# Turning back the rows of every fourth head by four transposes instead of four float32 products with a 36-column constant

## The chip, the cores and the metric

The kernel runs on one core of one Trainium2 chip. The metric is the device time of one execution in microseconds (us). The core's engines run side by side and are tied by semaphores: TensorE (PE in the profile; its weight loads are PEld), VectorE (DVE), ScalarE (ACT), GpSimd (POOL) and SyncE (SP), which issues transfers.

## The reference

Four ranges (batch entries) of 512 tokens with 128 channels go through two layers. Each layer is a cross attention to 77 context rows with 16 heads of 8 channels, followed by a feed-forward part: in layer 0 a gated one with rounded (fake-quantised) activations and weights, in layer 1 eight experts that are all computed and summed.

```python
def _L1_xattn_ref(x, context, context_mask, Wq, Wk, Wv, Wo):
    q = (x @ Wq).reshape(B, N, HEADS, hd).transpose(0, 2, 1, 3)
    k = (context @ Wk).reshape(B, M, HEADS, hd).transpose(0, 2, 1, 3)
    v = (context @ Wv).reshape(B, M, HEADS, hd).transpose(0, 2, 1, 3)
    scores = jnp.einsum('bhid,bhjd->bhij', q, k) * scale
    scores = jnp.where(context_mask[:, None, None, :], scores, max_neg)
    attn = jax.nn.softmax(scores, axis=-1)
    out = jnp.einsum('bhij,bhjd->bhid', attn, v)
    out = out.transpose(0, 2, 1, 3).reshape(B, N, DIM)
    return out @ Wo
...
    x = x + _L0_xattn_ref(_layernorm(x, axis=-1), ctx_768, ...)
    x = x + _L0_ffn_ref(_layernorm(x, axis=-1), ...)
    x = x + _L1_xattn_ref(_layernorm(x, axis=-1), ctx_768, mask_BxS2_bf1, ...)
    x = x + _L1_ffn_ref(_layernorm(x, axis=-1), ...)
```

Layer 0's attention is the same with biases and without a mask.

## The kernel before

All data stays on the chip between the stages. A unit `u` is one range in one layer, so there are eight: ranges 0 to 3 in layer 0 and 0 to 3 in layer 1. Within a layer the work of the four ranges is interleaved, and in layer 1 it is interleaved with the experts' products as well. The order is written out by hand: the table `ORDERS` holds one list of jobs for each engine and layer, and each engine walks its list strictly in order. A job is named `job.range`, or `job.range.part`; in TensorE's lists the digits behind `@` are the PSUM banks that the job writes. Before a job takes a bank, TensorE waits until the last owner's reader has freed it (`freed`, L893 to L897; `one_bank`, `score_banks`).

The jobs of one range's attention, in the order in which they depend on one another:

- `xt`, `q`: transposes of the normalised input and the query product.
- `tok`: scores by token, from which VectorE takes row maxima (L700); `max`: transposes of these maxima (L1051).
- `key.b.0` to `key.b.2`: scores again, with keys as rows and 512 tokens as columns, in three chunks of the 4 x 78 key rows. Each chunk writes four banks, a bank for each of the four row groups (L991 to L1001). ScalarE then takes the exponential of two banks at a time (L504, two instructions for each chunk), and each of the two frees its two banks.
- `pva`, `pvb`: the weighted values. Chunks 0 and 1 hold the first three heads of each group of four and give `ova`, chunk 2 holds the fourth head and gives `ovb` (L1009, L1017; copied by ScalarE at L516 and L523). In both, a row group of 32 partitions holds the heads' 8 channels and, in further rows, the sums of the exponentials; columns are the 512 tokens. In `ovb` only 9 of each 32 rows are used: 8 channels and one sum.
- `on`: the rows are turned back, so that tokens are rows again. `ova` takes four transposes of 128 x 128 into one bank (L1030). `ovb` takes, for each of four blocks of 128 tokens, a float32 product with the constant `fold` into a second bank (L1034). `fold` has 128 rows and 36 columns, 0 and 1, that pick the 4 x 8 channels and the 4 sums out of the 128 rows. The last of these products raises `on_put`.
- VectorE's part of `on` waits for `on_put`, takes reciprocals of the sums in both banks (L711, L712), multiplies (L718, L720) and raises `o_normed`, which frees both banks.
- `ot`, `wo`: four transposes of the result (L950), copied by ScalarE (L535), and the output product (L1045), which VectorE adds to `x` (L727) before it takes the statistics of the next normalisation.

In layer 1, `w1` and `w2` are the experts' products with three float32r products of 512 columns each (L1099 to L1101 and L1110 to L1112), ScalarE applies GELU twice (L573, L574), and VectorE takes the rest (L782).

TensorE's list puts behind the eight `on` jobs: in layer 0 `key.1.1`, `key.2.1`, `pva.3` and `wqt.1` (a weight's transposes, then `wo.2`, `ot.3`); in layer 1 `key.1.1`, `w2.2`, `key.3.0` and `w1.34`. Jobs named in the table `FILL` put products of a matrix of ones (L891) ahead of some jobs.

Of the kernel before, what the change touches and what calls it, by code (L numbers as in the profile page):

```python
# [11 lines left out]
ALU = mybir.AluOpType  # L12
# [4 lines left out]
NT = S // 128  # L17
M, MP = 77, 78
C = 96
H, HD = 16, 8  # L20


R, HR4 = 4, 4
# [21 lines left out]
H_DVE = [n for n in range(3 * B) if n not in H_POOL]  # L45
LN_EPS = 1e-5
EPS32 = float(np.finfo(np.float32).eps)
FOLD = R * HD + R
CW = 128 + HR4 + 1 + 2 + FOLD
LEAD = B * MP + D  # L50


# [89 lines left out]
def build(nc, a, out):  # L142
    with ExitStack() as ctx:
        def sb(name, shape, dt=F32):
            return ctx.enter_context(nc.sbuf_tensor(name, shape, dt))
# [19 lines left out]
        cst = sb("cst", [128, CW])  # L165
        ident = cst[:, 0:128]
        kmask = cst[:, 128:128 + HR4]
        sel = cst[:, 128 + HR4:129 + HR4]
        bq = cst[:, 129 + HR4:131 + HR4]

        fold = cst[:, 131 + HR4:131 + HR4 + FOLD]
        unread = sb("unread", [1, 2])
        magic = sb("magic", [128, 1])
        magicp = sb("magicp", [128, 1])
# [21 lines left out]
        p = sb("p", [PR, NC, R, S])  # L196
# [16 lines left out]
        sg = tbuf[:, 2 * S:6 * S].rearrange("p (n c) -> p n c", n=4)  # L213
        hq = tbuf[:, :].bitcast(BF16).rearrange("p (b n c) -> p b n c", b=B, n=3)
        rda = sb("rda", [128, NT * R, 3])
        rdb = sb("rdb", [128, NT, R])

        wgu = sb("wgu", [128, 6, D])
        wg0, wu0 = wgu[:, 0:3, :], wgu[:, 3:6, :]
# [50 lines left out]
        def bank_of(job, L, b, part=0, i=0):  # L270
            return banks[:, at[job, L, b, part][i], :]
# [343 lines left out]
        def _(dve):  # L615
            link_n = [0]

            def link(ins):

                link_n[0] += 1  # L620
                ins.then_inc(q["dve_self"], 1)
                dve.wait_ge(q["dve_self"], link_n[0])
# [69 lines left out]
            def attention(L):  # L692
                for job, b, j in order(L, "DVE"):
# [12 lines left out]
                                                       ALU.add, ALU.subtract).then_inc(q["q_lo"], 1)  # L706
                    if job == "on":
                        oa = bank_of("on", L, b).rearrange("p (n w) -> p n w", w=32)
                        ob = bank_of("on", L, b, 0, 1)[:, 0:FOLD * NT].rearrange("p (t w) -> p t w", t=NT)
                        dve.wait_ge(q["on_put"], u + 1)  # L710
                        nc.vector.reciprocal(rda[:, :, :], oa[:, :, 24:27])  # L711
                        link(nc.vector.reciprocal(rdb[:, :, :], ob[:, :, R * HD:FOLD]))  # L712
                        if u >= 1:
                            dve.wait_ge(q["ot_put"], u)
                        if u == B:
                            dve.wait_ge(q["d_put"], B)
                        w = on.rearrange("p t (g w) -> p (t g) w", w=32)
                        nc.vector.tensor_tensor(w[:, :, 0:24].rearrange("p n (h d) -> p n h d", d=HD), oa[:, :, 0:24].rearrange("p n (h d) -> p n h d", d=HD),  # L718
                                                rda[:, :, :].unsqueeze(3).broadcast_to([128, NT * R, 3, HD]), ALU.mult)
                        nc.vector.tensor_tensor(on.rearrange("p t (g w) -> p t g w", w=32)[:, :, :, 24:32], ob[:, :, 0:R * HD].rearrange("p t (h d) -> p t h d", d=HD),  # L720
                                                rdb[:, :, :].unsqueeze(3).broadcast_to([128, NT, R, HD]), ALU.mult).then_inc(q["o_normed"], 1)
                    if job == "wo":
                        dve.wait_ge(q["att_put"], u + 1)
                        if L == 0:
# [137 lines left out]
            for n in range(3 * B):  # L862
                b, i3 = divmod(n, 3)
                w = IT[i3]
# [16 lines left out]
        def _(pe):  # L881
# [71 lines left out]
            def attention(L):  # L953
                for job, b, j in order(L, "PE"):
# [71 lines left out]
                    if job == "on":  # L1026
                        bank = one_bank("on", L, b, "o_normed", u + 1)
                        pe.wait_ge(q["ova_copied"], u + 1)
                        for t in range(NT):
                            nc.tensor.transpose(bank[:, 128 * t:128 * t + 128], ova[:, 128 * t:128 * t + 128], ident)  # L1030
                        bank = one_bank("on", L, b, "o_normed", u + 1, 1)
                        pe.wait_ge(q["ovb_copied"], u + 1)
                        for t in range(NT):
                            ins = mm(bank[:, FOLD * t:FOLD * t + FOLD], ovb[:, 128 * t:128 * t + 128], fold, start=True, stop=True)  # L1034
                        ins.then_inc(q["on_put"], 1)
                    if job == "ot":
                        bank = one_bank("ot", L, b, "ot_copied", u + 1)
# [113 lines left out]
def shape_constants():  # L1151
    cst = np.zeros((128, CW), np.float32)
    cst[:, 0:128] = np.eye(128)
    d = np.arange(128)
    cst[:, 128:128 + HR4] = (d // HD % HR4)[:, None] == np.arange(HR4)[None]
    cst[d % 32 == MASKROW, 128 + HR4] = -NEG
    for r in range(R):
        for i in range(HD):
            cst[32 * r + i, 131 + HR4 + HD * r + i] = 1.0
        cst[32 * r + HD, 131 + HR4 + R * HD + r] = 1.0  # L1160

    vmask = np.zeros((PR, NC, R, 32), np.float32)
    for c, (lo, w) in enumerate(CHUNKS):
        head, pos = np.divmod(lo + np.arange(w), MP)
        for h in range(HR4):
            here = (head == h) & (pos < M)
            vals, sums = (HD * h, 24 + h) if c < 2 else (0, HD)
            if (c < 2) == (h < 3):
                vmask[0:w, c, :, vals:vals + HD] += here[:, None, None]
                vmask[0:w, c, :, sums] += here[:, None]  # L1170

    kmo = np.zeros((128, KR + 128), np.float32)
    for h in range(HR4):
        for s in range(2):
            kmo[d % 32 == 2 * h + s, MP * h:MP * h + M] = -1.0
    kmo[d % 32 == MASKROW, KR:] = 1.0
    return cst, vmask.reshape(PR, NC * D), kmo
# [48 lines left out]
```

## Time and profile before

| | us |
|---|---|
| median of three runs | 294.57 (294.12 to 296.31) |
| the profiled execution's own time | 294.16 |
| its span, first to last instruction | 292.4 |
| TensorE busy (matmuls, weight loads) | 265.2 (91%), 191.4 (65%) |
| VectorE, ScalarE, GpSimd busy | 204.6, 203.9, 101.9 |
| mean granted TensorE clock | 0.985 of full speed |

Times inside the execution are read from the span's start. A row of the timeline gives the start, the length, the engine and line, the operation with its tiles and shapes, a count of merged instructions and, in brackets, how long the engine idled before it and what released it. Matmuls are pipelined: one may start while the last is still marked busy, so distances between starts say more than lengths. The rest of the span is spent around the first and last instruction, 1.8 us.

### The profile page before, as it was taken

What the parts mean: (1) busy time and instruction counts of PE and PEld (TensorE: products, weight loads), DVE (VectorE), ACT (ScalarE), POOL (GpSimd) and SP (SyncE); (2) the same over time, 40 slices, a digit from 0 to 9 for tenths busy, and PEclk for the clock granted to TensorE, in tenths of its full rate; (3) what the DMA queues carried; (4) which work ended last, traced back from release to release, by engine and by line L of the source; (5) the groups of instructions that cost most, each with busy time, mean ns of one, the idle gap of its engine ahead of it and who ended that gap; (6) DMA issues with size and microseconds to landing.
All of it is one profiled execution on the core that took longest, in us unless ns stands there. A gap on an engine that the chain in (4) does not pass through costs nothing.

```text
span 292.4 us, 5817 instructions
## 1 busy us (share of the span) xinstructions
PE 265.2 (91%) x2103; PEld 191.4 (65%) x2107; DVE 204.6 (70%) x535; ACT 203.9 (70%) x303; POOL 101.9 (35%) x119
## 2 busy tenths in 40 slices
PE   8998989999989537779899999999999999999993
PEld 7875454765677326656555687776778578788872
DVE  3997776935896887799836787591548357745764
ACT  5736765298439738222677958898999987957991
POOL 3892995079940400210211000550202702107180
PEclk9999999999999897999999999999999999999998
DMA  7636000000000000000000000000010000010001
GB/s 229 173 109 185 3 2 1 2 2 2 0 1 2 0 0 0 2 0 3 2 1 2 0 2 0 2 0 3 0 38 1 0 2 0 0 39 0 0 1 72
DMA packets 4573, 6.47 MB, mean 22 GB/s; under 512 B 1181, under 2 KB 2898, under 8 KB 4546
## 3 DMA queue, kind: packets, MB, share of 16 engines
q1 hardware_dynamic: 3426, 3.47, 4.0%
q0 software_dynamic: 848, 2.35, 2.7%
q8 instruction: 17, 0.28, 0.4%
q10 hardware_dynamic: 272, 0.28, 0.3%
q14 instruction: 10, 0.08, 0.1%
HBM read 5.06 MB, written 1.05 MB: 21 GB/s over the span
## 4 chain that ended last, share of the span: by engine, by line
PE 52%; DVE 6%; ACT 2%; issue 1%; POOL 1%; DVEq 0%; POOLq 0%
PE ps L1110 6%; PE ps L1099 6%; PE ps L1112 5%; PE ps L1100 5%; PE ps L1101 5%; PE ps L1111 5%; PE ps L1009 3%; PE ps L991 2%; PE ps L950 2%; PE ps L971 1%; PE ps L1017 1%; PE ps L1045 1%; PE ps L1088 1%; PE ps L1034 1%; DVE mxr L700 1%
## 5 line engine op out<-in xcount | busy, mean ns | idle before, releaser
L782 DVE TENSOR_TENSOR hhl<-hf,hhl 128x512 fp32r<-128x512 f32 x64 | 42.8, 689 | 27.1 <-ACT hf L574 24.5
L504 ACT ACTIVATE p<-ps 117x1024 f32<-117x1024 f32 (+1 forms) x48 | 46.2, 1021 | 15.2 <-PE ps L1001 15.2
L700 DVE TENSOR_REDUCE mxr<-ps 128x8 f32<-128x616 f32 x64 | 47.6, 793 | 12.6 <-PE ps L981 12.3
L573 ACT ACTIVATE hhl<-ps,b 128x512 fp32r<-128x512 f32 x64 | 46.1, 720 | 10.8 <-PE ps L1112 6.1
L574 ACT ACTIVATE hf<-ps,b 128x512 f32<-128x512 f32 x64 | 46.2, 722 | 0.0
L891 PE MATMUL ps<-ones 128*128 128x128 f32 x230 | 35.9, 303 | 1.8 <-POOL ones L390 1.0
L891 PEld LDWEIGHTS ps<-ones 128*128 128x128 f32 x230 | 32.5, 213 | 7.0 <-issue 3.5
L347 POOL TENSOR_SCALAR veps<-mv 128x4 f32<-128x4 f32 x16 | 5.2, 328 | 80.7 <-DVE mv L630 80.4
L447 POOL TENSOR_TENSOR lq<-ebase,lg 128x32 f32<-128x32 f32 x4 | 22.4, 5588 | 19.0 <-DVE lg L821 18.9
L1110 PE MATMUL ps<-hhl,w2l 128*128 128x512 f32 x64 | 26.8, 418 | 0.0
L1099 PE MATMUL ps<-x1buf,w1l 128*128 128x512 f32 x64 | 26.4, 412 | 0.0
L1112 PE MATMUL ps<-hhl,w2h 128*128 128x512 f32 x64 | 25.3, 395 | 0.0
L1100 PE MATMUL ps<-x1buf,w1h 128*128 128x512 f32 x64 | 25.2, 393 | 0.0
L1101 PE MATMUL ps<-x1buf,w1h 128*128 128x512 f32 x64 | 25.2, 393 | 0.0
L1111 PE MATMUL ps<-hhl,w2h 128*128 128x512 f32 x64 | 25.1, 392 | 0.0
L443 POOL TENSOR_SCALAR s<-s 128x4 f32<-128x4 f32 x4 | 2.2, 548 | 58.9 <-DVE s L813 58.9
L642 DVE TENSOR_SCALAR xn<-x,mv,rstd 128x128 f32<-128x128 f32 x48 | 14.5, 366 | 5.3 <-POOL rstd L348 5.2
L348 POOL TENSOR_TENSOR rstd<-veps,mhalf 128x4 f32<-128x4 f32 x16 | 17.2, 1075 | 1.3
L627 DVE BATCH_NORM_STATS2 stats<-x 128x6 f32<-128x128 f32 x64 | 13.9, 280 | 4.9 <-DMA x<-in_x 4.5
L971 PE MATMUL ps<-kbd,qhi 32*128 32x312 f32 x128 | 13.3, 400 | 4.0 <-DVE mxr L700 2.2
L971 PEld LDWEIGHTS ps<-kbd,qhi 32*128 32x128 f32 x128 | 6.5, 181 | 15.8 <-issue 7.3
L1110 PEld LDWEIGHTS ps<-hhl,w2l 128*128 128x128 f32 x64 | 12.0, 188 | 5.7 <-DVE hhl L782 1.5
(188 smaller groups left out, 569.8 us busy)
## 6 DMA issues: line engine op xcount, KB each, us to landing
x<-in_x SPq DMA_DIRECT2D x4, 256.0 KB, 4.6
w1raw<-in_w POOLq DMA_DIRECT2D x1, 1024.0 KB, 6.3
w2raw<-in_w POOLq DMA_DIRECT2D x1, 1024.0 KB, 6.8
out<-xn SPq DMA_DIRECT2D x4, 256.0 KB, 2.0
ctxw<-in_ctxw SPq DMA_DIRECT2D x1, 280.0 KB, 4.8
kmo<-in_kmo POOLq DMA_DIRECT2D x1, 220.0 KB, 7.2
ctxw<-in_ctxw ACTq DMA_DIRECT2D x1, 192.5 KB, 4.0
wqo<-in_wqo SPq DMA_DIRECT2D x1, 192.0 KB, 4.9
```

The source lines that it names most:

```text
L504: act.activation(p[0:w, j, 2 * half:2 * half + 2, :], pair_of("key", u, j, half)[0:w], ACT.Exp, scale=SCALE).then_inc(q["p_ready"], 1)
L573: act.activation(hh[:, b % HR, :], bank_of("w1", 1, b), ACT.Gelu, bias=b1[:, b % NH:b % NH + 1])
L574: act.activation(hf[:, b % HF, :], bank_of("w1", 1, b), ACT.Gelu, bias=b1[:, b % NH:b % NH + 1]).then_inc(q["gelu_ready"], 1)
L700: nc.vector.tensor_reduce(mxr[:, u % 2, j, 2 * half:2 * half + 2, :], heads[:, :, :, 0:M], AX.X, ALU.max).then_inc(q["tok_maxed"], 1)
L782: nc.vector.tensor_tensor(hl[:, b % HR, :], hf[:, b % HF, :], hh[:, b % HR, :].bitcast(F32), ALU.subtract).then_inc(q["h_lo"], 1)
L891: mm(bank[:, 0:128], ones[:, :], ones[:, :], start=True, stop=True)
L1099: mm(bank, w1l[:, w], xh1[:, i, :], start=True, stop=False)
L1100: mm(bank, w1h[:, w], xl1[:, i, :], start=False, stop=False)
L1101: mm(bank, w1h[:, w], xh1[:, i, :], start=False, stop=True).then_inc(q["w1_put"], 1)
L1110: mm(ysum, w2l[:, w], hh[:, n % HR, :], start=first, stop=False)
L1111: mm(ysum, w2h[:, w], hl[:, n % HR, :], start=False, stop=False)
L1112: mm(ysum, w2h[:, w], hh[:, n % HR, :], start=False, stop=last).then_inc(q["w2_done"], 1)
```

## The change

The second half of `on` becomes the same as its first: four transposes of `ovb` against the identity, 128 columns each, in place of four products with `fold`. The bank that VectorE reads then holds, for each block of 128 tokens, four groups of 32 columns of which 9 are used, in place of 36 packed columns. VectorE's second reciprocal and second product read it with a step of 32 columns. `fold` leaves the table of constants, which shrinks from 171 to 135 columns. The lists of jobs, banks, waits and fill products stay as they are, and every engine's instructions stand in the same order as before.

```diff
-FOLD = R * HD + R
-CW = 128 + HR4 + 1 + 2 + FOLD
+CW = 128 + HR4 + 1 + 2
...
-        fold = cst[:, 131 + HR4:131 + HR4 + FOLD]
...
-        rdb = sb("rdb", [128, NT, R])
+        rdb = sb("rdb", [128, NT * R])
...
                     if job == "on":
                         oa = bank_of("on", L, b).rearrange("p (n w) -> p n w", w=32)
-                        ob = bank_of("on", L, b, 0, 1)[:, 0:FOLD * NT].rearrange("p (t w) -> p t w", t=NT)
+                        ob = bank_of("on", L, b, 0, 1).rearrange("p (n w) -> p n w", w=32)
                         dve.wait_ge(q["on_put"], u + 1)
                         nc.vector.reciprocal(rda[:, :, :], oa[:, :, 24:27])
-                        link(nc.vector.reciprocal(rdb[:, :, :], ob[:, :, R * HD:FOLD]))
+                        link(nc.vector.reciprocal(rdb[:, :], ob[:, :, HD]))
...
-                        nc.vector.tensor_tensor(on.rearrange("p t (g w) -> p t g w", w=32)[:, :, :, 24:32], ob[:, :, 0:R * HD].rearrange("p t (h d) -> p t h d", d=HD),
-                                                rdb[:, :, :].unsqueeze(3).broadcast_to([128, NT, R, HD]), ALU.mult).then_inc(q["o_normed"], 1)
+                        nc.vector.tensor_tensor(w[:, :, 24:32], ob[:, :, 0:HD], rdb[:, :].unsqueeze(2).broadcast_to([128, NT * R, HD]), ALU.mult
+                                                ).then_inc(q["o_normed"], 1)
...
                         pe.wait_ge(q["ovb_copied"], u + 1)
                         for t in range(NT):
-                            ins = mm(bank[:, FOLD * t:FOLD * t + FOLD], ovb[:, 128 * t:128 * t + 128], fold, start=True, stop=True)
+                            ins = nc.tensor.transpose(bank[:, 128 * t:128 * t + 128], ovb[:, 128 * t:128 * t + 128], ident)
                         ins.then_inc(q["on_put"], 1)
...
-    for r in range(R):
-        for i in range(HD):
-            cst[32 * r + i, 131 + HR4 + HD * r + i] = 1.0
-        cst[32 * r + HD, 131 + HR4 + R * HD + r] = 1.0
```

## Rows read from the trace of the kernel before

**Rows 1.** The page's chain that ended last, shares by engine.
```profile
PE 52%; DVE 6%; ACT 2%; issue 1%; POOL 1%; DVEq 0%; POOLq 0%
```
**Rows 2.** Table of stretches: busy (instructions) of PE, PEld, DVE, ACT, POOL; clock; DMA.
```profile
238.00:287.00 49.00, 49.00 (x236) 39.95 (x235) 32.53 (x86) 39.50 (x67) 16.55 (x8) 1.00 0.02 6
```
**Rows 3.** Groups by line, weight loads: busy us, mean ns, idle before.
```profile
L1034 PEld LDWEIGHTS ps<-cst,tbuf 128*128 128x128 f32 x64 | 7.8, 192 | 0.0
```
**Rows 4.** Timeline of TensorE, layer 1, at on.1 and at a lone transpose job.
```profile
170.06 0.60 PE L1030 MATMUL ps<-cst,tbuf 128*128 128x128 f32 x4
170.49 0.98 PE L1034 MATMUL ps<-cst,tbuf 128*128 128x36 f32 x8
171.31 0.47 PE L1110 MATMUL ps<-hhl,w2l 128*128 128x512 f32 x1
...
224.90 0.60 PE L950 MATMUL ps<-cst,xn 128*128 128x128 f32 x4
225.25 0.47 PE L1099 MATMUL ps<-x1buf,w1l 128*128 128x512 f32 x1
```
**Rows 5.** Timeline of TensorE, layer 1, at the gate's products of 16 columns.
```profile
261.35 0.95 PE L1088 MATMUL ps<-gwhl,x1buf 128*128 128x16 f32 x8
262.15 0.48 PE L1099 MATMUL ps<-x1buf,w1l 128*128 128x512 f32 x1
```
**Rows 6.** Timeline of ScalarE, weight loads and VectorE behind on.0, layer 0.
```profile
39.26 1.02 ACT L504 ACTIVATE p<-ps 117x1024 f32<-117x1024 f32 x1 [1.44 <-PE ps L1001]
...
40.61 0.21 PEld L991 LDWEIGHTS ps<-qhi,kbd 32*117 32x117 f32 x4
...
41.74 0.28 DVE L720 TENSOR_TENSOR tbuf<-ps,rdb 128x128 f32<-128x128 f32 x1
...
42.35 0.18 PEld L991 LDWEIGHTS ps<-qhi,kbd 32*78 32x78 f32 x4 [0.96 <-issue]
```
**Rows 7.** Timeline, the same at on.1 of layer 0 and on.0 of layer 1.
```profile
57.97 1.02 ACT L504 ACTIVATE p<-ps 117x1024 f32<-117x1024 f32 x1 [3.83 <-PE ps L1001]
...
59.33 0.21 PEld L991 LDWEIGHTS ps<-qhi,kbd 32*117 32x117 f32 x4
...
149.20 1.02 ACT L504 ACTIVATE p<-ps 117x1024 f32<-117x1024 f32 x1 [0.51 <-PE ps L1001]
...
150.64 0.21 PEld L991 LDWEIGHTS ps<-qhi,kbd 32*117 32x117 f32 x4 [0.20 <-issue]
```
**Rows 8.** Timeline of VectorE, layer 0, scalings and on.3.
```profile
69.40 1.09 DVE L642 TENSOR_SCALAR xn<-x,mv,rstd 128x128 f32<-128x128 f32 x4
...
73.79 2.32 DVE L642 TENSOR_SCALAR xn<-x,mv,rstd 128x128 f32<-128x128 f32 x4
...
77.42 0.46 DVE L711 RECIPROCAL rda<-ps 128x48 f32<-128x48 f32 x1 [0.60 <-PE ps L1034]
```
**Rows 9.** Timeline of ScalarE and weight loads behind on.2, layer 1.
```profile
211.09 0.72 ACT L574 ACTIVATE hf<-ps,b 128x512 f32<-128x512 f32 x1
...
212.30 0.18 PEld L991 LDWEIGHTS ps<-qhi,kbd 32*117 32x117 f32 x4
```
**Rows 10.** Timeline of ScalarE behind on.1 and on.3, layer 1.
```profile
173.67 0.69 ACT L573 ACTIVATE hhl<-ps,b 128x512 fp32r<-128x512 f32 x1 [2.15 <-PE ps L1101]
...
240.20 0.69 ACT L581 ACTIVATE wgu<-ps,b2s 128x512 f32<-128x512 f32 x1 [0.89 <-PE ps L1112]
```
**Rows 11.** Groups by line, VectorE's products of on.
```profile
L718 DVE TENSOR_TENSOR tbuf<-ps,rda 128x384 f32<-128x384 f32 x8 | 4.5, 558 | 0.3
...
L720 DVE TENSOR_TENSOR tbuf<-ps,rdb 128x128 f32<-128x128 f32 x8 | 2.2, 281 | 0.0
```
**Rows 12.** Table of stretches, between the two layers.
```profile
106.00:114.00 8.00, 3.85 (x18) 3.70 (x20) 5.47 (x12) 4.01 (x5) 0.00 (x0) 0.79 0.00 0
```
**Rows 13.** Timeline of ScalarE at the start.
```profile
4.70 0.98 ACT L463 ACTIVATE hbuf<-ctxw 97x936 f32<-97x936 f32 x1 [1.77 <-DMA ctxw<-in_ctxw]
5.62 0.53 ACT L459 ACTIVATE kbd<-ps,cst 128x312 fp32r<-128x312 f32 x1
```

## Prediction

> **What bounds the kernel now.** I read four views, from the whole to the place. First the chain that ended last: half of the span lies on TensorE, a few per cent on each other engine [rows 1]. Then the table of stretches: from 238 to 287 us TensorE is busy in all 49.00 of 49.00 us, while ScalarE has 39.50 and VectorE 32.53, and the granted clock is 1.00 [rows 2]. So a shorter TensorE stretch there should come off the end one for one. Third the groups by line: the products with the constant, L1034, are 64 weight loads for 32 statements, so each float32 product runs as two passes [rows 3]. Last the timeline around each of the eight `on` jobs (`on.0` to `on.3` in layer 0 at 39, 58, 71 and 76 us, in layer 1 at 149, 170, 211 and 237 us), since they stand beside different work: what counts is what TensorE does next, and whether that was ready.
>
> **One job's saving.** In layer 1 `on.1` starts its first four transposes at 170.06, the products at 170.49, and the next product at 171.31: 0.43 + 0.82 = 1.25 us [rows 4]. The change leaves the first four and replaces the 0.82. Four transposes with another 128-column weight load behind them took that 0.43; four with a 512-column product behind them took 225.25 - 224.90 = 0.35 us [rows 4]. So the new job takes 0.43 + 0.35 = 0.78 us, a saving of 1.25 - 0.78 = 0.47; I use 0.46, and 0.82 - 0.44 = 0.38 as its lower bound (as if nothing behind it overlapped).
>
> Why the pass and not the width of 36 columns is what is paid: eight passes of 16 columns (L1088) took 262.15 - 261.35 = 0.80 us, eight of 36 columns 0.82 [rows 4, 5]. A pass costs 0.10 us whichever; the job goes from eight passes to four. Against this stands a rule of the Trainium skill ("TensorE: Matmul & The Clock Gate", "Back-to-back issue gap"): the gap goes by the columns that are streamed, about 60 cycles for up to 64 and 134 for 128. By that page's figures, as an estimate, eight passes of 36 columns would be 0.20 us and four of 128 would be 0.22, and the change would save nothing. This trace does not agree: 16 and 36 columns took the same 0.80 and 0.82 us.
>
> **Place by place.** The saving counts only where nothing else holds the work behind the job.
>
> Layer 0, `on.0`. Behind it comes the score job `key.1.1`, two of whose banks are freed by the first exponential of `key.1.0`. That ran from 39.26 for 1.02 us, so to 40.28; `key.1.1` loaded its weights at 40.61, 0.33 later [rows 6]. Is 0.33 the normal distance from a release to a score job's first load? The next one, `key.1.2`, waited for the normalisation: 41.74 + 0.28 = 42.02, load at 42.35, again 0.33 [rows 6]. So `key.1.1` is already held by the exponential, not by the products, and TensorE will wait where it multiplied. The normalisation itself comes 0.46 earlier and `key.1.2` with it, but its exponentials queue on ScalarE behind those of `key.1.1`. I take 0; the upper end is 0.46.
>
> Layer 0, `on.1`: 57.97 + 1.02 + 0.33 = 59.32, and the load came at 59.33 [rows 7]. 0, upper end 0.46.
>
> Layer 0, `on.2` and `on.3`. Behind them come the value products and a weight transpose, and after `on.3` VectorE is on the path: its reciprocals at 77.42 waited 0.60 us for the products [rows 8], and TensorE then waits for the normalised rows. Both jobs together bring the data up to 0.92 earlier, VectorE can use the 0.60 that it idled, and more only if the scalings ahead of it (L642, from 73.79, right behind `on.2`) move too. They took 2.32 us, where the same four took 1.09 at 69.40, so something other than `on.2` stretched them [rows 8]. Between 0.60 and 0.92 I take 0.70, near the idle time.
>
> Layer 1, `on.0`: 149.20 + 1.02 + 0.33 = 150.55 against a load at 150.64 [rows 7]. 0.09, upper end 0.46.
>
> Layer 1, `on.1`: matrix products of the last layer follow that have all they need, and ScalarE next waits 2.15 us for TensorE at 173.67 [rows 10]. The whole 0.46 (0.38).
>
> Layer 1, `on.2`: the score job behind it shares a bank with a GELU that ended at 211.09 + 0.72 = 211.81; with 0.33 that allows 212.14, and it loaded at 212.30 [rows 9]. 0.16, upper end 0.46.
>
> Layer 1, `on.3`: as `on.1`; ScalarE waits 0.89 us for TensorE at 240.20 [rows 10], so what follows starts earlier with it. 0.46 (0.38).
>
> **Edits that I cost at nothing.** VectorE's two operations on the products' bank keep their sizes (16 reciprocals, 128 products) and only step by 32 columns. The neighbour L718 reads the other bank with that very step: 384 elements took 558 ns against 281 for 128, so (558 - 281) / 256 = 1.1 ns each, no more than the engine spends otherwise [rows 11]. If the step did cost, three of these blocks (`on.0`, `on.2`, `on.3` of layer 0) have TensorE waiting behind them. I bound it from above by the 558 of L718 in place of 281: 0.28 each, 0.8 in all; from below by nothing. The constant is 36 columns narrower, 36 x 4 x 128 bytes or 18 KB less to load. It is first used at 5.62 by ScalarE, which until then copied the context (4.70 + 0.98) [rows 13]: that copy hides the transfer, so 0; without that cover it could be a few tenths. No instruction changes its place and no wait is added.
>
> **The sum.** 0 + 0 + 0.70 + 0.09 + 0.46 + 0.16 + 0.46 = 1.87 us. From the profiled execution's own 294.16 that is 292.3; from the median of 294.57, which lies 0.41 above it, 292.7. I say 292.5. With the lower bounds (0.60 + 2 x 0.38 = 1.36) it is 292.8 to 293.2, with the upper ends in half of the doubtful places (0.92 + 4 x 0.46 = 2.76) 291.4 to 291.8.
>
> **Rivals.**
> *The whole saving arrives.* 8 x 0.46 = 3.68 gives 290.5 to 290.9. For it: TensorE is the chain, and where a job starts earlier the exponentials behind it may too. Against: the three equalities of release plus 0.33 with the load that was seen. Chance 0.20.
>
> *Nothing arrives.* The old eight passes stream 8 x 36 = 288 columns, the new four 4 x 128 = 512. Were columns what is paid, a job would not get shorter, and the time would stay at 294.2 to 294.6; it also stays near there if the freed time turns into waits in every place, or if VectorE's step takes 0.8 of it back. Against: 0.80 and 0.82 for 16 and 36 columns [rows 4, 5]. Chance 0.12. The Trainium skill's rule on the gap ("TensorE: Matmul & The Clock Gate", "Back-to-back issue gap") is this case.
>
> *Slower: the clock.* Ordinary products become transposes. Suppose that transposes keep TensorE's granted clock at its upper level of 2.4 GHz less well than products do. The trace shows a fall where TensorE stood mostly idle, 0.79 granted in 106 to 114 us with 3.85 of 8.00 us busy: 0.21 x 8 = 1.7 us of full clock withheld [rows 12]. One such stretch where TensorE is the bound takes back nearly all of the 1.87; two make it 1.5 us slower than before, and from the third on (3 x 1.7 - 1.87 = 3.2) it is slower by over 1%, about 297.7. Against: from 238 to 287 us, with many transposes in it, the clock stayed at 1.00 [rows 2], and a job's eight transposes last under 1 us between products. The Trainium skill says what would speak for it ("TensorE: Matmul & The Clock Gate", "Part 4: PE-mode transpose"): a transpose does not count as TensorE being busy in the way a product does. Chance 0.08, of which 0.05 over the 1%.
>
> **How the numbers follow.** The forecast has 0.60, with its own range of 291.4 to 293.2. About 1%, 2.9 us, is what a measurement of this kernel can tell from no change, so faster means under 291.6: the whole-saving case (0.20) and the forecast's edge (0.02), 0.22. Slower is 0.05 from the clock. The same is the rest, 0.73. The range reaches from 290.7, the middle of the whole-saving case, to 294.2, the lower edge of the case that nothing arrives: it leaves out some 0.08 below and 0.12 above.
>
> **What the profile after would show.** Each `on` job as eight transposes of one pass: eight weight loads where there were twelve, so 32 loads in L1034's place where there were 64 of 192 ns [rows 3]. A second group of about 0.35 to 0.44 us instead of 0.82. Right about the places: in layer 0 a gap on TensorE of about 0.3 to 0.4 us behind `on.0` and `on.1`, put down to ScalarE's exponentials or to issue, and the 0.60 of VectorE before `on.3`'s reciprocals gone; in layer 1 no new gap behind `on.1` and `on.3`. The distance between the starts of `on.0` in layer 0 and `on.0` in layer 1 shorter by 0.7, and from there to the end by 1.2. Wrong if the gaps are absent (then the whole saving comes), if VectorE's L712 or L720 grow, or if a stretch that had a clock of 1.00 shows less.

## The result and the profile after

The changed kernel takes 293.99 us in the median of 22 runs (292.79 to 296.25), the kernel before 294.92 in 22 runs beside them, 0.93 us more. The ratio of the runs is 0.9961 with an interval of 0.9942 to 0.998: 1.15 us less, between 0.6 and 1.7. The time lies in the range of 290.7 to 294.2 and the gain is under 1%, as forecast. But of the forecast gain of 1.87 us only half (by the medians) to three fifths (by the ratio) arrived.

The profiled execution of the changed kernel is no shorter than the one of before (own time 294.46, span 292.7, mean granted clock 0.983), because single executions of either kernel differ by up to 3.6 us, in good part by when TensorE ran slowly (second experiment). So the two traces are compared place by place.

Groups by line of the changed kernel (busy us, mean ns, idle before); lines have moved up by three (L1034 is L1031, L504 is L501, L718 and L720 are L715 and L717):

```profile
L715 DVE TENSOR_TENSOR tbuf<-ps,rda 128x384 f32<-128x384 f32 x8 | 4.5, 558 | 0.3
L1031 PEld LDWEIGHTS ps<-cst,tbuf 128*128 128x128 f32 x32 | 3.7, 141 | 0.0
...
L717 DVE TENSOR_TENSOR tbuf<-ps,rdb 128x128 f32<-128x128 f32 x8 | 2.2, 281 | 0.0
```

There are 32 weight loads in place of 64 [rows 3], and VectorE's products keep their 558 and 281 ns [rows 11]: the step of 32 columns costs them nothing. Timeline of TensorE at `on.1` of layer 1, changed kernel:

```profile
171.35 0.60 PE L1027 MATMUL ps<-cst,tbuf 128*128 128x128 f32 x4
171.79 0.60 PE L1031 MATMUL ps<-cst,tbuf 128*128 128x128 f32 x4
172.15 0.48 PE L1107 MATMUL ps<-hhl,w2l 128*128 128x512 f32 x1
```

The second group takes 172.15 - 171.79 = 0.36 us in place of 0.82 [rows 4], a saving of 0.46 as forecast. Behind `on.0` of layer 0 (ScalarE and weight loads, changed kernel):

```profile
40.27 1.94 ACT L501 ACTIVATE p<-ps 117x1024 f32<-117x1024 f32 x2 [1.44 <-PE ps L998]
40.54 0.47 PEld L1031 LDWEIGHTS ps<-cst,tbuf 128*128 128x128 f32 x4
41.62 0.21 PEld L988 LDWEIGHTS ps<-qhi,kbd 32*117 32x117 f32 x4 [0.61 <-issue]
```

The first of the two merged exponentials ends near 40.27 + 1.02; with 0.33 that gives the load at 41.62. TensorE now waits where it multiplied [rows 6]. All this is as forecast. Layer 0's `on.2` and `on.3` are not (VectorE and GpSimd, changed kernel):

```profile
74.16 2.44 DVE L639 TENSOR_SCALAR xn<-x,mv,rstd 128x128 f32<-128x128 f32 x4
74.52 1.27 POOL L385 TENSOR_TENSOR w2l<-w2raw,w2h 128x512 fp32r<-128x512 f32 x1
...
77.41 0.46 DVE L708 RECIPROCAL rda<-ps 128x48 f32<-128x48 f32 x1
...
80.38 1.27 POOL L385 TENSOR_TENSOR w1l<-w1raw,w1h 128x512 fp32r<-128x512 f32 x1
80.61 1.07 DVE L685 TENSOR_SCALAR eclip<-eclip 128x2 f32<-128x2 f32 x1
81.71 0.17 DVE L686 RECIPROCAL csc<-eclip 128x2 f32<-128x2 f32 x1
```

The 0.60 us of idle time before the reciprocals is gone [rows 8], but 3 us later an instruction on two columns, L685, takes 1.07 us. It ends at 81.68, GpSimd's subtraction beside it at 81.65. The same pair in the kernel before:

```profile
79.75 1.27 POOL L388 TENSOR_TENSOR w1l<-w1raw,w1h 128x512 fp32r<-128x512 f32 x1
80.61 0.43 DVE L688 TENSOR_SCALAR eclip<-eclip 128x2 f32<-128x2 f32 x1
```

There too it ends (81.04) just behind the subtraction (81.02). In comparing these times, mind that the changed kernel's execution is 0.75 us late at 67.5 us (mostly from its start, see the table): a reciprocal at 77.41 in place of 77.42 is 0.75 early against the work ahead of it, and a subtraction at 80.38 in place of 79.75 is nearly where it was. VectorE became early and ran into GpSimd, which had not moved with it. The second place is `on.3` of layer 1, changed kernel:

```profile
238.69 0.69 DVE L779 TENSOR_TENSOR hhl<-hf,hhl 128x512 fp32r<-128x512 f32 x1 [0.95 <-ACT hf L571]
...
240.22 0.45 DVE L708 RECIPROCAL rda<-ps 128x48 f32<-128x48 f32 x1
240.26 0.69 ACT L578 ACTIVATE wgu<-ps,b2s 128x512 f32<-128x512 f32 x1 [0.45 <-PE ps L1109]
...
241.23 0.40 PE L1109 MATMUL ps<-hhl,w2h 128*128 128x512 f32 x1
241.29 0.28 DVE L717 TENSOR_TENSOR tbuf<-ps,rdb 128x128 f32<-128x128 f32 x1
...
241.62 0.19 PEld L1096 LDWEIGHTS ps<-x1buf,w1l 128*128 128x128 f32 x1 [0.43 <-DVE tbuf L717]
```

The same in the kernel before:

```profile
238.19 0.69 DVE L782 TENSOR_TENSOR hhl<-hf,hhl 128x512 fp32r<-128x512 f32 x1 [0.95 <-ACT hf L574]
...
239.72 0.45 DVE L711 RECIPROCAL rda<-ps 128x48 f32<-128x48 f32 x1
...
240.79 0.28 DVE L720 TENSOR_TENSOR tbuf<-ps,rdb 128x128 f32<-128x128 f32 x1
...
241.16 0.19 PEld L1099 LDWEIGHTS ps<-x1buf,w1l 128*128 128x128 f32 x1
```

This load belongs to `w1.36`, which writes bank 1, one of the two that `on.3` wrote: it waits until VectorE has read them. Before the change it came 0.09 us behind the end of VectorE's product (241.07) and did not wait. ScalarE's next instruction did come earlier with TensorE (its wait shrank from 0.89 us at 240.20 [rows 10] to 0.45 at 240.26). VectorE did not: it follows a GELU of products ahead of `on.3`, for which it waits 0.95 us in both kernels, and turns to `on.3` 1.53 us behind that, in both.

The table gives for stretches between fixed VectorE instructions (named by their time in the kernel before) how many us longer (+) or shorter (-) each profiled execution is than that of before. The kernels are those of the experiments; "unchanged" is the kernel before, profiled again.

| stretch, what lies in it | forecast | unchanged | layer 0 only | layer 1 only | changed | bank | ahead | clear |
|---|---|---|---|---|---|---|---|---|
| 0 to 16.5, start | 0 | +1.22 | +1.16 | +0.52 | +1.00 | +0.13 | +0.43 | +0.23 |
| 36.2 to 67.5, L0 on.0, on.1 | 0 | -0.14 | -0.20 | -0.15 | -0.26 | -0.10 | +0.14 | -0.25 |
| 67.5 to 81.5, L0 on.2, on.3 | -0.70 | 0.00 | -0.14 | 0.00 | -0.15 | -0.14 | -0.76 | -0.76 |
| 81.5 to 121.4, between the layers | 0 | +0.98 | +0.86 | +0.28 | +0.74 | +0.28 | +0.71 | +0.72 |
| 141.8 to 168.0, L1 on.0 | -0.09 | -0.20 | -0.03 | -0.04 | -0.23 | -0.22 | -0.13 | -0.12 |
| 168.0 to 175.2, L1 on.1 | -0.46 | 0.00 | 0.00 | -0.45 | -0.45 | -0.45 | -0.46 | -0.46 |
| 189.8 to 219.6, L1 on.2 | -0.16 | +0.01 | +0.01 | -0.18 | -0.18 | -0.18 | -0.16 | -0.18 |
| 219.6 to 242.1, L1 on.3 | -0.46 | 0.00 | +0.03 | -0.45 | -0.48 | -0.47 | -0.44 | -0.47 |
| 242.1 to 244.2, behind it | 0 | 0.00 | 0.00 | +0.27 | +0.28 | +0.02 | +0.02 | +0.02 |

Read against the unchanged kernel (to take out what any second execution shows), the changed one has -0.12, -0.15, -0.03, -0.45, -0.18, -0.48 and +0.28 at the `on` jobs, -1.13 in all, and two smaller shifts between them (-0.14 at 175 to 190 and +0.18 at 121 to 142 us) that some of the kernels with transposes show and others not; these two stay unexplained. The measured gain is 1.15. Its interval is from 0.6 to 1.7, and the unchanged kernel's second execution moved by up to 0.20 in stretches without a change, so that it is luck that the two sums agree so well; the 0.12 of layer 0's `on.0` and `on.1` and the 0.03 of layer 1's `on.0` are not told from nothing.

### The profile page after: what moved, and what is told of

It is laid out like the page before. It is cut to its first block, busy times and chain, and to the rows that moved or that the text cites. A ratio compares the mean times of both kernels' runs of the same rounds, so it can differ in the third digit from the quotient of the medians.

```text
span 292.7 us, 5757 instructions
## 1 busy us (share of the span) xinstructions
PE 265.0 (91%) x2075; PEld 189.3 (65%) x2075; DVE 205.5 (70%) x535; ACT 203.7 (70%) x303; POOL 101.6 (35%) x119
## 4 chain that ended last, share of the span: by engine, by line
PE 53%; DVE 5%; ACT 2%; issue 2%; POOL 1%; DVEq 0%; POOLq 0%
PE ps L1107 6%; PE ps L1096 6%; PE ps L1109 5%; PE ps L1097 5%; PE ps L1098 5%; PE ps L1108 5%; PE ps L1006 3%; PE ps L988 2%; PE ps L947 2%; PE ps L968 1%; PE ps L1014 1%; PE ps L1042 1%; PE ps L1085 1%; DVE mxr L697 1%; ACT p L501 1%
## 5 line engine op out<-in xcount | busy, mean ns | idle before, releaser
L501 ACT ACTIVATE p<-ps 117x1024 f32<-117x1024 f32 (+1 forms) x48 | 46.2, 1021 | 15.1 <-PE ps L998 15.0
L888 PE MATMUL ps<-ones 128*128 128x128 f32 x230 | 36.8, 308 | 1.5 <-POOL ones L387 1.0
L888 PEld LDWEIGHTS ps<-ones 128*128 128x128 f32 x230 | 33.5, 219 | 6.5 <-issue 2.9
```

Of the source, the lines that this page charges most:

```text
L501: act.activation(p[0:w, j, 2 * half:2 * half + 2, :], pair_of("key", u, j, half)[0:w], ACT.Exp, scale=SCALE).then_inc(q["p_ready"], 1)
L888: mm(bank[:, 0:128], ones[:, :], ones[:, :], start=True, stop=True)
```

## Experiments

**One layer at a time.** Transposes where `TURNED` is true (the other kernel has L == 0 there), products with the constant elsewhere, VectorE's part accordingly; the table of constants keeps its 171 columns.

```diff
+def TURNED(L, b):
+    return L == 1
...
+                            if TURNED(L, b):
+                                ins = nc.tensor.transpose(bank[:, 128 * t:128 * t + 128], ovb[:, 128 * t:128 * t + 128], ident)
+                            else:
+                                ins = mm(bank[:, FOLD * t:FOLD * t + FOLD], ovb[:, 128 * t:128 * t + 128], fold, start=True, stop=True)
```

> Transposes in layer 1's four on jobs only; layer 0 keeps the products with the constant, and the table of constants keeps its 171 columns. Theory (the saving counts place by place): 0.09 + 0.46 + 0.16 + 0.46 = 1.17 us less, ratio 0.996, and in the profile VectorE's work behind on.1 of layer 1 comes 0.45 earlier against the work ahead of it, that behind on.3 0.47. Rival (what the changed kernel lost at the start and between the layers, 0.9 and 0.6 to 1.3 us, comes of the layer-0 part or of the narrower table): neither loss is there now, so this kernel is at least as fast as the full change, 1.2 us or more less than before, and the kernel with layer 0 alone gains nothing.

> Transposes in layer 0's four on jobs only; layer 1 keeps the products with the constant, and the table keeps its 171 columns. Theory (place by place): 0.70 to 0.75 behind on.3, about 0 at on.0 and on.1, so 0.7 us less, ratio 0.9975, with the lower clock stretch ahead of layer 1 between 6 and 14 us long from run to run as in the kernel before. Rival (the shorter layer-0 part lengthens the lower clock stretch between the layers, where TensorE waits): the 0.75 is given back by 0.6 to 1.3 us between 106 and 125 us; ratio 1.000 or above, to 1.002.

Measured: layer 1 alone 0.9973 (0.9946 to 0.9999), layer 0 alone 0.9976 (0.9956 to 0.9997). These intervals are too wide to split 1.15 us. The places are not: layer 1 alone has -0.45, -0.18 and -0.45 at `on.1` to `on.3` and +0.27 behind `on.3`, -0.81 in all; layer 0 alone has -0.14 of the forecast 0.70. So in layer 0 the step failed without any part of layer 1, and the +0.27 comes without any part of layer 0. The rival, that the layer-0 part lowers the clock between the layers, is not needed: the unchanged kernel has +0.98 there.

**The unchanged kernel again, and the wide table.**

```diff
-CW = 128 + HR4 + 1 + 2
+CW = 128 + HR4 + 1 + 2 + 36
```

> The kernel before, unchanged, run once more so that each of its runs lists its mean granted TensorE clock. Theory (where the clock's lower stretches fall varies from run to run of one and the same kernel): ratio 1.000 within 0.002, with single runs from about 294 to 297.5 us, and the mean granted clock of a run falling in step with its time (about 0.985 at 294.1, about 0.97 at 296). Rival (the clock of the kernel before is steady, and the change alone disturbed it): all runs list 0.985 and the spread of times has another cause.

> The changed kernel with its table of constants padded by 36 unread columns, so that its transfer is as large as before (171 columns). Rival (the narrower transfer shifts the start, and costs the 0.9 us by which the changed kernel's first key product came late): that product comes at 4.7 us instead of 5.4, and the time falls by 0.7 to 0.9 against the changed kernel, ratio about 0.993. Theory (the transfer has no part in it): ratio as with the changed kernel, 0.996, and the start varies as in every other run.

Measured: unchanged 0.9994 (0.9967 to 1.0021), wide table 0.9963 (0.9939 to 0.9987) against the changed kernel's 0.9961. No part of the transfer shows, within about 0.9 us by the two intervals. Table of stretches between the layers, the kernel before and then the same kernel's second profile (busy of PE, PEld, DVE, ACT, POOL; granted clock):

```profile
106.00:120.00 14.00, 8.93 (x57) 8.16 (x59) 10.17 (x24) 8.17 (x8) 0.98 (x2) 0.88 0.01 1
```

```profile
106.00:120.00 14.00, 8.94 (x37) 7.63 (x38) 10.72 (x21) 8.10 (x7) 0.00 (x0) 0.63 0.00 1
```

The same program is granted 0.88 or 0.63 of full speed there, that is 1.7 or 5.2 us of the 14 withheld, while TensorE is busy for only 8.9 of them. Over single runs of the unchanged kernel the mean clock goes from 0.986 (293.8 and 294.0 us) through 0.980 (294.4 to 295.9) to 0.970 (296.0), but the slowest run (297.4) has 0.977: the mean clock alone does not tell the time, and where the clock is low may matter as well as for how long. The start varies too (+0.13 to +1.22 in the table). TensorE's first instructions in the kernel before and then in its second profile:

```profile
0.98 3.85 PE L891 MATMUL ps<-ones 128*128 128x128 f32 x20 [0.98 <-POOL ones L390]
```

```profile
0.98 4.63 PE L891 MATMUL ps<-ones 128*128 128x128 f32 x20 [0.98 <-POOL ones L390]
```

In both, the passes start 0.21 us apart at first and 0.11 apart later, and this turn comes at 3.9 us in the one and 6.9 in the other (6.3 in the changed kernel, 4.5 in the one with the bank), though the profile's granted clock reads 1.00 throughout. What the changed kernel's profiled execution lost at the start and between the layers is of the kind and size that the unchanged kernel shows too.

**GpSimd's job and the bank, one at a time, with a control.**

```diff
     (0, "POOL"): """
...
-        w2split.2 w1split.1 w1split.2 wo.1 hclear.0 w2split.3 kmx.0 w1split.3 wo.2 wo.3
+        w2split.2 w1split.1 w1split.2 wo.1 hclear.0 w2split.3 kmx.0 wo.2 wo.3 w1split.3
...
     (1, "PE"): """
...
-        w1.33@0 w2.29 w2.30 on.3@15 w1.34@6 w2.31 w1.35@7 w2.32@0 w1.36@1 w1.37@4 ot.3@5 lg.2@6 w2.33 wo.3@5 w1.38@6 w1.39@7 w2.34 w1.40@1 w2.35 w2.36
+        w1.33@0 w2.29 w2.30 on.3@15 w1.34@6 w2.31 w1.35@7 w2.32@0 w1.36@2 w1.37@4 ot.3@5 lg.2@6 w2.33 wo.3@5 w1.38@6 w1.39@7 w2.34 w1.40@1 w2.35 w2.36
```

> The changed kernel with one job of GpSimd moved: w1split.3 (a cast of 0.61 and a subtraction of 1.27 us) stands behind wo.3 in place of ahead of wo.2. Theory (the 0.7 us saved at layer 0's on.2 and on.3 was given back at once, because VectorE's first small instruction of round.2 ends only when GpSimd's subtraction ends): that instruction (1.07 us in the changed kernel, 0.43 before) falls to below 0.3, VectorE's work behind it comes 0.6 us earlier against its work ahead of on.2, and the time falls by about 0.6 against the changed kernel, ratio about 0.994. Rival (the long instruction is long for a reason of its own, and GpSimd's end beside it is chance): it stays near 1 us, and the ratio stays at 0.996.

> The changed kernel with one PSUM bank changed: w1.36 in layer 1 writes bank 2, idle since key.3.2, in place of bank 1, which VectorE's part of on.3 frees. Theory (of the 0.47 saved at layer 1's on.3, 0.27 was given back because w1.36 waits for that bank, and VectorE, held by ScalarE's GELU, turns to on.3 no sooner than before): the gap of 0.39 between the starts ahead of w1.36 falls to 0.23 and the work behind 244 us comes 0.2 to 0.3 earlier against that ahead of 238, so the time falls by about 0.25, ratio about 0.995. Rival (w1.36 waits for something else, such as its own queue's GELU): the gap moves to the next products and nothing is gained, ratio 0.996.

> Control: the kernel before, products with the constant kept, with both edits (w1split.3 behind wo.3, w1.36 in bank 2). Theory: they help only where the transposes have made TensorE early. The first small instruction of round.2 can lose 0.1 to 0.25 of its 0.43 us, w1.36 does not wait, so 0 to 0.25 us less, ratio 0.999 to 1.000. Rival (GpSimd's job and the bank cost the kernel before as much): 0.9 us less, ratio 0.997.

> The changed kernel with both edits. Theory (the two losses are what separates the measured 1.0 to 1.15 us from the forecast 1.87): 0.6 and 0.25 come on top, so about 2.0 us less than before, ratio about 0.993, and in the profile the distance from layer 0's tok.3 maxima to layer 1's last experts is shorter than in the kernel before by about 1.8 apart from the lower clock stretch between the layers. Rival (what is won is again taken up by the next wait, at the table of scales or at ScalarE's GELU): ratio 0.995 to 0.996 as with the change alone.

Measured: job moved 0.9982 (0.9956 to 1.0007), bank 0.9935 (0.9907 to 0.9962), control with both 1.0057 (1.0031 to 1.0084), changed with both 0.9988 (0.9965 to 1.0011).

The bank: the forecast of the place held. Timeline of the kernel with the bank alone:

```profile
240.07 0.39 PE L1109 MATMUL ps<-hhl,w2h 128*128 128x512 f32 x1
240.07 0.19 PEld L1096 LDWEIGHTS ps<-x1buf,w1l 128*128 128x128 f32 x1
240.13 0.28 DVE L717 TENSOR_TENSOR tbuf<-ps,rdb 128x128 f32<-128x128 f32 x1
240.30 0.39 PE L1096 MATMUL ps<-x1buf,w1l 128*128 128x512 f32 x1
```

`w1.36` starts 0.23 behind the product ahead of it in place of 0.39, before VectorE is done with `on.3`, and +0.28 becomes +0.02. By their times the two kernels are not told apart: the intervals of 0.9935 and 0.9961 overlap.

The moved job: the mechanism was right and the new place wrong, so that the time missed its forecast of 0.994. Timeline of the kernel with that job moved:

```profile
79.70 0.14 DVE L685 TENSOR_SCALAR eclip<-eclip 128x2 f32<-128x2 f32 x1
...
84.30 2.58 DVE L639 TENSOR_SCALAR xn<-x,mv,rstd 128x128 f32<-128x128 f32 x4
...
85.02 1.27 POOL L385 TENSOR_TENSOR w1l<-w1raw,w1h 128x512 fp32r<-128x512 f32 x1
```

L685 fell from 1.07 to 0.14 us and the stretch from 67.5 to 81.5 gained 0.76, the forecast 0.70. But behind `wo.3` the same subtraction meets the scalings of `ln.3`, which take 2.58 us in place of 1.1 with TensorE waiting for them. Over 84 to 94 us, the changed kernel and then the one with the job moved:

```profile
84.00:94.00 10.00, 9.01 (x68) 7.39 (x67) 7.44 (x27) 6.41 (x11) 1.40 (x2) 1.00 0.01 2
```

```profile
84.00:94.00 10.00, 8.00 (x51) 7.07 (x50) 6.56 (x19) 4.67 (x7) 2.14 (x3) 0.83 0.01 2
```

TensorE stood idle longer, and behind that its clock fell: 0.83 in the mean of these 10 us, where it had been 1.00. Both together cost 3.0 us between 81.5 and 92.0 against the kernel before, in the control as well. The control shows two things more: it gained 0.00 at 67.5 to 81.5 and +0.02 at 242.1, so neither edit helps without the transposes. And with both edits on both sides, the transposes are worth 1.0057 - 0.9988 = 0.69%, some 2.0 us, give or take 1 by the two intervals. Over the stretches with a forecast and the one behind them, the pair's two profiled executions differ by 0.76, 0.00, 0.45, 0.19, 0.45 and 0.02 us, 1.87 in all.

**GpSimd's jobs out of the way.** First simply ahead, from `wo.0` on and in GpSimd's idle time before it; then (clear) held back by two waits to where VectorE runs reductions or waits. Both have `w1.36` in bank 2. Of GpSimd's list of layer 0 the end is shown: of the changed kernel, ahead, clear.

```
w2split.1 wo.0 w1split.0 w2split.2 w1split.1 w1split.2 wo.1 hclear.0 w2split.3 kmx.0 w1split.3 wo.2 wo.3
w2split.1 w1split.0 w2split.2 w1split.1 w1split.2 wo.0 kmx.0 w2split.3 w1split.3 wo.1 hclear.0 wo.2 wo.3
w2split.1 w1split.0 w2split.2 wo.0 w1split.1 w1split.2 w2split.3 w1split.3 wo.1 hclear.0 kmx.0 wo.2 wo.3
```

The two waits of the last one:

```diff
                     pool.wait_ge(q["k_split_pool"], 1)
+                    xn_wait(pool, B + 1)
                     mask_rows()
                 if job == "w1split":
+                    if b == 0:
+                        pool.wait_ge(q["tok_maxed"], 2 * NT * (B - 1) + 1)
```

> The changed kernel with w1.36 in bank 2, and GpSimd's independent jobs of layer 0 (the weights' splits and kmx) moved ahead, into its idle 11 us before wo.0 and between wo.0 and wo.1, so that none of them runs beside VectorE's scalings and its table of scales from 74 to 82 us. Theory (GpSimd's subtractions hold VectorE's scalings up, and that swallowed layer 0's share of the gain): the four scalings of ln.1 take 1.1 us in place of 2.4, the first instruction of round.2 0.14 in place of 1.07, on.2 and on.3 keep their 0.7 up to 82 us, so about 0.7 less than with the bank alone: ratio 0.991 to 0.992, and 1.9 less than the control with the same edits and the products kept. Rival (the job behind wo.3 cost 1.5 us by its place, and any other place of these jobs costs as much elsewhere): ratio 0.995 or above.

> Control: the kernel before, products with the constant kept, with the same two edits (w1.36 in bank 2, GpSimd's independent jobs ahead). Theory: the scalings of ln.1 get shorter by 1.2 us here too, but on.3's reciprocals then wait that much longer for TensorE's products (0.60 idle now, 1.5 or more then), so that only the 0.3 us at round.2 is won: 0.3 less, ratio 0.999. Rival (GpSimd's jobs are what costs, in both kernels alike, and the products with the constant are hidden): as much less as in the changed kernel, 0.7 to 1.5, ratio 0.995 to 0.998.

> The changed kernel with w1.36 in bank 2 and GpSimd's independent jobs in stretches in which VectorE runs reductions or waits: two splits from 52 us, held back until the first maxima of tok.3, four between wo.0 and wo.1, and kmx held back until ln.1's scalings are done. Theory (GpSimd's subtractions hold up VectorE's scalings, casts and small products between tiles in SBUF, not its reductions from PSUM): nothing is lost at 50 us (0.55 with the jobs simply ahead), the scalings of ln.1 take 1.1 us, the first instruction of round.2 0.14, layer 0 gains 0.7 between 67 and 82 us, and the whole is 0.5 to 0.7 under the changed kernel with the bank alone: ratio 0.990 to 0.992. Rival (the forecast gain of layer 0 cannot be had without a like loss elsewhere): ratio 0.9935 to 0.995, as with the bank alone or with the jobs ahead.

Measured: ahead 0.9944 (0.9925 to 0.9964, six runs), its control with the products kept 1.0007 (0.9978 to 1.0036), clear 0.9933 (0.9906 to 0.9959). The pair of the jobs ahead tests the forecast without the job behind `wo.3`: same edits on both sides, and 1.0007 - 0.9944 = 0.63%, 1.86 us, against 1.87 forecast. Its two intervals leave about 1 us on either side, so that the figures agree so well is luck; what is shown is that the pair gains more than 0.8 us and that each place with a forecast gains about what was forecast (0.76, 0.05, 0.46, 0.16 and 0.47 us between the pair's profiled executions). Not forecast is a further 0.39 from 36.2 to 67.5 us, of which 0.27 comes from the split at 50 us (below), which costs the control 0.82 us and the changed kernel 0.55. Timeline of VectorE with the jobs ahead, changed kernel and then control:

```profile
74.12 1.11 DVE L639 TENSOR_SCALAR xn<-x,mv,rstd 128x128 f32<-128x128 f32 x4
...
77.36 0.46 DVE L708 RECIPROCAL rda<-ps 128x48 f32<-128x48 f32 x1 [1.42 <-PE ps L1031]
...
80.56 0.14 DVE L685 TENSOR_SCALAR eclip<-eclip 128x2 f32<-128x2 f32 x1
```

```profile
74.37 1.11 DVE L642 TENSOR_SCALAR xn<-x,mv,rstd 128x128 f32<-128x128 f32 x4
...
78.00 0.46 DVE L711 RECIPROCAL rda<-ps 128x48 f32<-128x48 f32 x1 [1.80 <-PE ps L1034]
```

In the control the scalings shrink from 2.32 to 1.11 us just the same, and VectorE then waits 1.80 us for TensorE in place of 0.60: nothing gained, as expected. With the transposes the stretch keeps its 0.76. In absolute time the kernel with the jobs ahead is no better than with the bank alone, because the splits that now run at 50 us hit two small VectorE instructions (0.55 us in this kernel, 0.82 in its control). With the jobs ahead, changed kernel:

```profile
49.57 1.28 POOL L385 TENSOR_TENSOR w1l<-w1raw,w1h 128x512 fp32r<-128x512 f32 x1
50.44 0.47 DVE L742 CAST mx<-mxr 128x64 fp32r<-128x64 f32 x1
...
50.94 0.67 DVE L743 TENSOR_TENSOR mx<-mxr,mx 128x64 f32<-128x64 f32 x1
```

They take 0.20 and 0.23 in the changed kernel with the jobs in their old place. Held back (clear), the jobs cost nothing there, and every place shows about its forecast gain. Its ratio of 0.9933 falls short of the 0.990 to 0.992 expected, and its interval overlaps that of the bank alone: 2.0 us less than before (1.2 to 2.8) is shown, a lead over the bank alone is not.

**Keeping TensorE busy between the layers.** As the last kernel, with products of ones in TensorE's idle 5.3 us.

```diff
-     1, ('nt', 3, 0): 4, ('gate', 0, 0): 12, ('gate', 3, 0): 2, ('gate', 6, 0): 3, ('gate', 10, 0): 4, ('gate', 11, 0): 4},
+     1, ('nt', 3, 0): 4, ('gate', 0, 0): 12, ('gate', 3, 0): 2, ('gate', 6, 0): 3, ('gate', 10, 0): 4, ('gate', 11, 0): 4, ('gate', 12, 0): 16},
...
+            pe.wait_ge(q["silu_ready"], 9)
+            filled(gate_bank[0], 0, "gate", 3 * B)
             pe.wait_ge(q["h_ready"], len(H_DVE))
```

> As the last kernel, and 16 products of ones more behind the last up product of layer 0, in the 5.3 us in which TensorE waits for the second maximum over the whole (104.6 to 109.9 us in the changed kernel). Theory (the lower granted clock between the layers follows that idle stretch, and it is what makes the runs of one kernel differ): the lower stretch between 106 and 120 us is gone or shorter, 0.6 to 1.3 us are won on top, ratio about 0.988, and the runs of this kernel lie closer together. Rival (the clock falls for what went before, or the added products run late and keep the maximum waiting): the ratio is the same as or above the last kernel's, with the lower stretch still there or TensorE's product of the maximum later than 109.9.

Measured: 0.9947 (0.9917 to 0.9977), not below the last kernel's 0.9933. Over 106 to 119 us, without and then with the added products:

```profile
106.00:119.00 13.00, 9.71 (x46) 8.32 (x47) 9.55 (x23) 7.85 (x7) 0.04 (x1) 0.61 0.00 1
```

```profile
106.00:119.00 13.00, 9.77 (x65) 8.37 (x64) 9.34 (x22) 7.62 (x7) 0.70 (x2) 0.87 0.01 1
```

The profiled execution does show a higher clock there and is the shortest of all that were profiled (292.25 us). But the twelve runs fall into five from 292.25 to 292.93 and seven from 294.31 to 295.21: they do not lie closer together. Their mean clock is higher too (0.988 in the mean of the twelve, 0.980 without the products), and two runs at 0.988 took 292.25 and 295.21 us: something other than the mean clock separates them. What the slower ones lose was not seen; whether such products help stays open.

## Why the prediction was right and wrong

- **The cost of a job**: right. 0.36 us for the second group, 0.46 saved, and passes rather than columns are what is paid: the 512 columns of four transposes took less than half of the time of the 288 columns of eight passes. Its reading of the rival rule was not right. The figures that it took from the Trainium skill ("TensorE: Matmul & The Clock Gate", "Back-to-back issue gap") are given there for an isolated matmul, and the section says that in a stream of weight loads and matmuls the two together set the spacing; the trace agrees with that, at 0.10 us for a pass with its weight load. And that 16 and 36 columns took the same 0.80 and 0.82 us [rows 4, 5] does not speak against the rule, which has one figure for both; the four transposes' 0.35 [rows 4] was what spoke for the gain.
- **Edits costed at nothing**: right. VectorE's products kept 281 and 558 ns, and a table as wide as before gave 0.9963 against 0.9961.
- **Layer 0, `on.0` and `on.1`**: right; TensorE waits for the exponential in place of the products. `on.0` of layer 1 gave 0.03 where 0.09 was forecast; the measurement is too coarse for either.
- **Layer 1, `on.1` and `on.2`**: right, 0.45 and 0.18 against 0.46 and 0.16.
- **Layer 0, `on.2` and `on.3`**: wrong, 0.15 of 0.70. The step that failed is "VectorE can use the 0.60 that it idled". The idle time went, but the prediction did not ask what VectorE meets afterwards: an instruction that GpSimd's subtraction holds up until it ends (1.07 us in place of 0.14), and GpSimd's work in that stretch is tied to nothing that the change moves. The clue was in hand. The prediction saw four scalings take 2.32 us in place of 1.09 [rows 8], said that "something other than `on.2` stretched them", and did not look for it on GpSimd. With the jobs out of the way the term measured 0.76.
- **Layer 1, `on.3`**: the saving came (0.48), and 0.28 of it was given back 4 us later. The step that failed is "what follows starts earlier with it": the products that follow use the very bank of `on.3`, which is free only when VectorE, held by ScalarE, has read it. A wait that had 0.09 us of slack before the change had none after it. With another bank the term measured 0.45.
- **The sum**: 1.87 us was what TensorE gave. With both waits taken away on both sides it measured 1.86 (jobs ahead) and 2.0 (job behind `wo.3`), each give or take 1; in the kernel as it stands 0.55 + 0.28 of it went into two new waits, and 1.0 by this working (1.15 measured) was left.
- **The rivals**: the whole saving (3.68) did not come, for the reason given. That nothing arrives is excluded by the interval. The profiled execution did lose 0.7 us between the layers, where the clock is low, but the unchanged kernel's second execution lost 0.98 there, so this does not tell against the transposes. The clock was not lower with them: 0.980 in the mean of the 22 runs, 0.979 in the 12 runs of the unchanged kernel, and from 238 to 287 us it stayed at 1.00.

## What to carry to other kernels

When a wait is removed, follow the engine that became early through its next few instructions, and ask of each what else holds it: a buffer that the earlier work also wrote, or an engine beside it that did not move. An instruction that takes longer than its twin elsewhere can be a wait without a semaphore; look at what the other engines run at its end, since the views of waits do not list it. And when the gain is smaller than the spread of executions, compare traces place by place, with a second profile of the unchanged kernel as the measure of noise, and test a pair of kernels in which the suspected wait is removed from both.

## What the hardware showed

GpSimd can hold up VectorE without a semaphore. Beside GpSimd's subtraction of 128 x 512 (1.27 us) a single VectorE scaling of 128 columns in SBUF (of the four at 74.16) that otherwise takes 0.35 us took 1.43, one of two columns 1.07 in place of 0.14, a cast of 64 columns 0.47 in place of 0.20; VectorE's operations that read PSUM kept their times beside GpSimd's additions (L715 and L717 at 78 us: 0.56 and 0.28). The Trainium skill states this lock ("SBUF — State Buffer", "SBUF: two separate sides"): the two engines share a pair of ports that one instruction holds for its whole length, and VectorE needs it for operations in its two-port modes or with two inputs in SBUF. The traces agree in that the blocked instructions read only SBUF and end within 0.1 us of the end of GpSimd's instruction; that VectorE holds up GpSimd is not shown by these runs. Nor does every instruction of GpSimd hold VectorE up for its whole length, as that rule would have it. Beside this one on four columns, in the kernel before, the four scalings at 69.40 took their usual 1.09 us [rows 8]:

```profile
70.10 1.04 POOL L348 TENSOR_TENSOR rstd<-veps,mhalf 128x4 f32<-128x4 f32 x1
```

The granted clock of TensorE in one and the same stretch of one program was 0.88 in one execution and 0.63 in the next (106 to 120 us), both between its levels of 1.2 and 2.4 GHz, so that each is a mean over times at one and at the other. The single runs of that program lay between 293.8 and 297.4 us.
